# A moving limit of four indirect transfers in flight, and VectorE's side work in attention cut into smaller pieces

### What does this kernel compute?

```python
x = x + attn_a(layernorm(x))   # per-batch matrix and offset, RMS norm
x = x + ffn(layernorm(x))      # pass 0 of the experts
x = x + attn_b(layernorm(x))   # 16 heads of size 8, softmax over the keys
x = x + ffn(layernorm(x))      # pass 1 of the experts

def ffn(x):                    # 8 experts, hidden size 256, two per token
    logits = x @ router_w.T
    top_vals, top_idx = top_k(logits, 2)
    w = softmax(top_vals)
    y[e] = square(relu(x @ w1[e])) @ w2[e]
    return w[0] * y[top_idx[0]] + w[1] * y[top_idx[1]]
```

### What was edited?

Both limits become moving ones. Transfers of even and odd tiles count on semaphores of their own (`sent{b}0`, `sent{b}1`; `back{b}{u}0`, `back{b}{u}1`). Ahead of tile i GpSimd waits for the pair of tile i - 2 alone, so four transfers are in flight at most, as before. Whoever waited for one semaphore waits for both. In attention, `scale_piece(4)` goes from kk 0 to kk 4 of g = 2, `late_norm` from kk 0 and 1 to kk 4 and 5, and the steps from the two largest logits to the marks are cut in halves over kk 15, 0, 1, 2, 4 and 5, `batch_weights` going from 5 to 7. In GpSimd's program `split_out(b + 1, 1)` comes ahead of `early_rows`.

```diff
 def load_lines(f, b):
-                sp.wait_ge(G_(f"sent{b}"), 16 * SEND * (f + 1))
+                for odd in range(2):
+                    sp.wait_ge(G_(f"sent{b}{odd}"), 16 * SEND // 2 * (f + 1))
...
 def send(f, b, first=0, last=TPB):
                 for i in range(first, last):
-                    if i > first and i % 2 == 0:
-                        pl.wait_ge(G_(f"sent{b}"), 16 * (SEND * f + 2 * i))
+                    if i >= first + 2:
+                        pl.wait_ge(G_(f"sent{b}{i % 2}"), 16 * (SEND // 2 * f + 2 * (i // 2)))
                     for k in range(2):
                         pl.indirect_dma_start(xs[b], bass.IndirectOffsetOnAxis(ap=dest[:, b, k, i:i + 1], axis=0),
-                                              hbs[:, b, i, :], None).then_inc(G_(f"sent{b}"), 16)
+                                              hbs[:, b, i, :], None).then_inc(G_(f"sent{b}{i % 2}"), 16)
 def fetch(f, b, i):
-                if i % TPK == 2:
-                    pl.wait_ge(G_(f"back{b}{i // TPK}"), 16 * (TPB * f + 4))
-                elif i == TPK:
-                    pl.wait_ge(G_(f"back{b}0"), 16 * TPB * (f + 1))
+                if i >= 2:
+                    pl.wait_ge(G_(f"back{b}{(i - 2) // TPK}{i % 2}"),
+                               16 * (TPK * f + 2 * ((i - 2) % TPK // 2 + 1)))
...
                 for sent in ((0, 1), (), (2, 3), ())[b]:
-                    pl.wait_ge(G_(f"sent{sent}"), 16 * SEND * (f + 1))
+                    for odd in range(2):
+                        pl.wait_ge(G_(f"sent{sent}{odd}"), 16 * SEND // 2 * (f + 1))
...
             def mix_results(b, u, k):
-                pl.wait_ge(G_(f"back{b}{u}"), 16 * TPB)
+                for odd in range(2):
+                    pl.wait_ge(G_(f"back{b}{u}{odd}"), 16 * TPK)
...
+                if project:
+                    split_out(b + 1, 1)
                 if 1 <= b <= EARLY and g == 2:
                     early_rows(1, b - 1)
-                if project:
-                    split_out(b + 1, 1)
...
             def add_results(f, b, u, parts=(0, 1)):
-                dve.wait_ge(G_(f"back{b}{u}"), 16 * TPB * (f + 1))
+                for odd in range(2):
+                    dve.wait_ge(G_(f"back{b}{u}{odd}"), 16 * TPK * (f + 1))
...
-                elif g == 2 and kk == 0:
+                elif g == 2 and kk == 4:
                     scale_piece(b, 4, mv[:, 0:TPB], rs[:, 0:TPB])
                     dve.sem_inc(G_("scale_ready"), 1)
                 elif g == 2 and kk == 15:
                     dve.wait_ge(*max_taken("logits", b))
-                    largest_two()
+                    largest_of(0, TPK)
                 elif g == 3 and kk == 0:
-                    link(chosen_two())
+                    link(largest_of(TPK, TPB))
+                    largest_apart()
                 elif g == 3 and kk == 1:
+                    chosen_of(0, TPK)
+                elif g == 3 and kk == 2:
+                    link(chosen_of(TPK, TPB))
+                    link(chosen_numbers())
+                elif g == 3 and kk == 4:
                     if b:
                         dve.wait_ge(G_("places_early"), b)
-                    mark_two().then_inc(G_("both_early"), 1)
+                    link(mark_chosen())
                 elif g == 3 and kk == 5:
+                    marks_ahead().then_inc(G_("both_early"), 1)
+                elif g == 3 and kk == 7:
                     batch_weights(1, b)
...
-                if G == NG and kk < 2:
-                    late_norm(kk)
+                if G == NG and kk in (4, 5):
+                    late_norm(kk - 4)
```

More of the change, by code:

```diff
@@ L656, in fetch @@
                                           bass.IndirectOffsetOnAxis(ap=dest[:, b, k, i:i + 1], axis=0)
-                                          ).then_inc(G_(f"back{b}{i // TPK}"), 16)
+                                          ).then_inc(G_(f"back{b}{i // TPK}{i % 2}"), 16)
             def fetch_start(f, b):
@@ L1398, in rows_apply, with largest_of, largest_apart, chosen_of @@
                 ins.then_inc(G_("rows_ready"), 1)
-            def largest_two():
[L1401 to L1404, removed]
+            def largest_of(first, last):
+                for i in range(first, last):
+                    ins = dve.max(m8b[:, i, :], lgb[:, i, :])
+                return ins
+            def largest_apart():
+                dve.tensor_tensor(d2[:], m8b[:, :, 1], m8b[:, :, 0], ALU.subtract).then_inc(G_("d2_ready"), 1)
+            def largest_two():
+                link(largest_of(0, TPB))
+                largest_apart()
+            def chosen_of(first, last):
+                for i in range(first, last):
+                    ins = dve.max_index(ixb[:, i, :], m8b[:, i, :], lgb[:, i, :])
+                return ins
+            def chosen_numbers():
+                return dve.tensor_copy(ixfb[:], ixb[:, :, 0:2])
             def chosen_two():
[L1407 to L1410, removed]
+                link(chosen_of(0, TPB))
+                return chosen_numbers()
             def batch_top_two(f, b, parts=(0, 1, 2)):
@@ L1425, in mark_two, with mark_chosen @@
             def mark_two():
+                link(mark_chosen())
+                return marks_ahead()
+            def mark_chosen():
                 io = iota[:, 0:E].rearrange("p (o e) -> p o e", o=1).broadcast_to([P, TPB, E])
@@ L1431, in mark_two, with marks_ahead @@
                 n = TPB * E
-                link(dve.tensor_tensor(marks[:, E:E + n].rearrange("p (t e) -> p t e", e=E), hot[:, 0], hot[:, 1], ALU.add))
+                return dve.tensor_tensor(marks[:, E:E + n].rearrange("p (t e) -> p t e", e=E), hot[:, 0], hot[:, 1], ALU.add)
+            def marks_ahead():
+                n = TPB * E
                 marked = marks[:].bitcast(F32)
```

4 lines of the change are left out of this document (2 added, 2 removed).

### What did one profiled run look like?

The page is one execution under the profiler, slowest core; times in us unless marked ns, Lnnn a source line. Parts: engine busy times, 40 slices in busy tenths (PEclk is TensorE's granted clock), DMA queues, the critical chain, the costliest instruction groups (busy, mean ns, idle before and its releaser), DMA issues.

```text
span 1181.6 us, 23171 instructions
## 1 busy us (share of the span) xinstructions
PE 956.0 (81%) x8466; PEld 535.1 (45%) x8466; DVE 913.8 (77%) x1938; ACT 723.5 (61%) x1429; POOL 476.1 (40%) x703
## 2 busy tenths in 40 slices
PE   2852887395899999999998999999999999995820
PEld 2341787393333434344343443343343333995820
DVE  6488774456999999789888999988999995674431
ACT  4130343251399988678786889786889889453310
POOL 2026555655544656115510415720411212436563
PEclk9765899696599999699897999897999999998865
DMA  6441434257100122100121110131110001442531
GB/s 225 129 134 41 121 116 131 74 165 256 32 19 5 57 92 76 39 2 5 56 92 39 50 37 9 35 127 43 45 47 7 14 7 52 135 128 79 146 115 55
DMA packets 96497, 89.80 MB, mean 76 GB/s; under 512 B 17021, under 2 KB 79616, under 8 KB 96258
## 3 DMA queue, kind: packets, MB, share of 16 engines
q1 hardware_dynamic: 88194, 71.54, 19.1%
q0 software_dynamic: 8192, 16.79, 5.0%
HBM read 44.98 MB, written 43.25 MB: 75 GB/s over the span
## 4 chain that ended last, share of the span: by engine, by line
PE 41%; DVE 29%; POOL 10%; issue 9%; DMA 7%; ACT 3%; SPq 0%; DVEq 0%; POOLq 0%
DVE mxp L1630 20%; PE acc L2123 15%; PE six L2082 9%; POOL hbs L655 4%; PE misc L2082 4%; POOL xs L645 4%; DMA hbs<-yd,dest 3%; POOL SC L655 2%; PE six L2044 2%; ACT PB L1168 2%; DMA SC<-yd,dest 2%; PE six L2095 2%; DMA xs<-hbs,dest 1%; PE six L1915 1%; PE six L1851 1%
## 5 line engine op out<-in xcount | busy, mean ns | idle before, releaser
L1630 DVE TENSOR_REDUCE mxp<-six 128x2 f32<-128x1024 f32 x512 | 593.0, 1217 | 48.0 <-PE six L2095 45.4
L1168 ACT ACTIVATE PB<-six 128x512 f32<-128x512 f32 x688 | 388.4, 598 | 72.9 <-PE six L2082 42.3
L2123 PE MATMUL acc<-PB,Vg 128*32 128x256 f32 x3920 | 329.3, 409 | 13.1 <-ACT SC L1155 13.1
L2095 PE MATMUL six<-K,Q 32*128 32x512 f32 x1024 | 275.4, 536 | 17.9 <-DVE mxp L1630 17.3
L2082 PE MATMUL six<-Q,K 32*128 32x512 f32 x688 | 282.9, 517 | 0.0
L1168 ACT ACTIVATE PB<-misc 128x512 f32<-128x512 f32 x336 | 201.0, 598 | 60.3 <-PE misc L2082 35.4
L2082 PEld LDWEIGHTS six<-Q,K 32*128 32x128 f32 x688 | 112.9, 189 | 155.8 <-ACT PB L1168 91.5
L2082 PE MATMUL misc<-Q,K 32*128 32x512 f32 x336 | 174.1, 518 | 0.0
L645 POOL DMA_INDIRECT xs<-hbs,dest x128 | 125.6, 982 | 96.0 <-DMA xs<-hbs,dest 33.1
L1065 ACT ACTIVATE PB<-PB 128x512 f32<-128x512 f32 x96 | 58.8, 612 | 136.9 <-DVE PB L1501 136.8
L2123 PEld LDWEIGHTS acc<-PB,Vg 128*32 128x32 f32 x3920 | 79.5, 110 | 136.8 <-issue 87.8
(11 more groups left out here) (325 smaller groups left out, 1040.4 us busy)
## 6 DMA issues: line engine op xcount, KB each, us to landing
yd<-PB SPq DMA_DIRECT2D x40, 256.0 KB, 4.9
kq<-parts SPq DMA_DIRECT2D x16, 512.0 KB, 3.1
K<-kq SPq DMA_DIRECT2D x16, 512.0 KB, 3.7
Q<-kq SPq DMA_DIRECT2D x16, 512.0 KB, 4.5
xs<-turned SPq DMA_DIRECT2D x4, 1472.0 KB, 12.6
K<-xs SPq DMA_DIRECT2D x20, 256.0 KB, 5.2
Q<-xs SPq DMA_DIRECT2D x20, 256.0 KB, 4.9
kq<-parts SPq DMA_DIRECT2D x16, 256.0 KB, 3.2
```

The source lines that it names most:

```text
L1168: act.activation(PB[:, s % 3, j, :], scores, ACT.Exp).then_inc(G_("act_taken"), 1)
L1630: dve.reduce_max(dst, taken_slot("max", s, i).rearrange("p (a n) -> p a n", a=2), AX.X).then_inc(G_("max_taken"), 1)
L2095: ins = pe.matmul(slot[:, c * BLK:(c + 1) * BLK], Q[rows, G % NG, t * P:(t + 1) * P], K[rows, G % NG, th * BLK:(th + 1) * BLK], start=True ...
L2123: ins = pe.matmul(acc[RB * j:RB * (j + 1), n], Vg[:, G % 2, t, j, :], PB[:, s % 3, j, n], start=(t == 0 and half == 0), stop=(t == TPB - 1 ...
```

### What were the times without the change?

| | us |
|---|---|
| median of 3 runs | 1173.79 |
| lowest and highest run | 1173.37, 1184.6 |
| the profiled execution | 1183.41 |
| its span, first to last instruction | 1181.6 |

### Did it help?

New time over old: 0.960, so faster.

The changed kernel takes 1130.7 us in the median of 10 runs (1119.7 to 1141.7), the kernel before 1173.8 beside it. The ratio is 0.960, with a 95% interval from 0.955 to 0.964: faster, by 43 us between the medians. The profiled execution took 1125.9 us.

A forecast was written before the change was run, and what follows sets the result against it. GpSimd's waits for its own indirect transfers were taken to bound head and tail, VectorE and TensorE attention. From the 1173.8 us median, 37.5 for the window and 3 for attention came off: 1133 us, range 1117 to 1148.

The forecast's parts named there:

- Ordinary waits disappear, landing does not grow with depth: Send and fetch: three steps, 3.75 us, cover landings of 2.2 and 2.6 us, leaving only the 0.30 us gap.
- Tail 22.2 us: After attention: GpSimd's 15 waits of 34.3 us shrink to plain gaps and two kept waits, gaining 22.2 us.
- wait for kept lines: Sign of being wrong: fetch(1,3) waits for the last store of results; a cover of some 3 us was expected.
- Head 15.3 us: Ahead of attention: GpSimd's 9 waits of 21.8 us shrink to plain gaps and one kept wait, gaining 15.3 us.
- the rival that the projections eat it: Batch 0's projections up to the first maxima set attention's start, so 15 us are lost: 1148 us, chance 0.08.
- Kept waits beside loads, 3.8 us each: fetch(0,0), fetch(1,0), fetch(1,1): waits beside direct loads of lines stay, the middle between 2.6 and 5.06 us.
- The rival by which the loads hold the whole window: All 5.06 us stay at three fetches, 4 to 10 us less gain: 1141 us, chance 0.15.
- Loads hold nothing, at 1122 us: Rival: fetches pass between load packets, kept waits near zero, 11 us more gain; chance 0.08.
- Added waits at zero: About twenty second-semaphore waits in load_lines, fetch_start, mix_results and add_results cost 0; bound 0.30 us each, 6 us.
- Attention 9 us in its own execution: VectorE's moved pieces in attention gain 9 us in the profiled execution, from -3 to 20.
- the term of `late_norm`: Attention: moving it to steps 4 and 5 gains half of a 7.0 us half-clock loss, between 0 and 7.
- Only 3 of the 9 us against the median: Attention's clock need not repeat with every run, so only 3 us of its gain count against the median.

The follow-up runs named there:

- depth_two: The changed kernel with pair i waiting for pair i - 1, so two transfers in flight in place of four; 1242.4 us, ratio 1.056.
- the window alone: The kernel before with only the moving limits of send and fetch, VectorE's pieces and GpSimd's order as before; 1135.3 us, ratio 0.969.
- pieces_only: The changed kernel, but GpSimd drains its transfers ahead of tiles 2, 4 and 6 as before, on the two semaphores; 1180.0 us, ratio 1.006.

### Why was the prediction right, and which steps missed?

Forecast 1133 us with a range from 1117 to 1148, measured 1130.7. The mechanism held; the sizes of two terms did not. Point by point:

- **Ordinary waits disappear, landing does not grow with depth: right for nearly all of them.** In fetch(1,3) of after the sixteen transfers start from 1094.79 to 1113.54 us, 18.75 in all, where 18.8 stood in the prediction. For the last two fetches, fetch(1,2) and fetch(1,3), the landing times of after (min, median, max) are

```profile
DMA to landing us min/median/max: 2.5/2.6/4.5
```

With two in flight it is 2.5 us in the median (fetch(1,3) of `depth_two`), with six 2.7. But single transfers land later than the 3.75 us that the window covers, also away from the loads: fetch(1,2) waits three times, 1.5 us above its plain gaps, where the prediction had nothing.

- **Tail 22.2 us: right.** From the start of fetch(1,0) to the last issue it was 129.6 us and is 106.7, 22.9 less (23.1 with the window alone). In part that is luck: 2.5 us less than I took were kept beside the loads, and most of it went into the 1.5 us of fetch(1,2) and a send(1,3) whose issues stood a little further apart. No wait for kept lines appeared ahead of fetch(1,3).
- **Head 15.3 us: right.** From send(0,2) to fetch(0,1) 80.6 us became 64.6, 16.0 less, and attention starts 16.5 us closer to the first send. So the rival that the projections eat it is out.
- **Kept waits beside loads, 3.8 us each: too high.** In after the idle time ahead of fetch(1,1)'s third and fourth pair is 0.66 and 2.31 us, 2.4 above two plain gaps of 0.30, and fetch(0,0) and fetch(1,0) keep 2.4 and 2.7. That is the lower of my two ends (2.6): pair 2 slips out and pair 3 waits. It makes some 4 us over three places, of which head and tail together show 1.4 in the end. The rival by which the loads hold the whole window is out.
- **Loads hold nothing, at 1122 us: out.** The traces with four in flight keep 2.4 to 2.7 us a place, and the one with six shows a transfer that lands in 5.8 us beside the loads against 2.7 in the median. What brings the time of this rival is a window deep enough to cover the hold, not its absence. With the rule of the Trainium skill behind it ("DMA: Bandwidth & Descriptors", Queues, rings and completion order) that each engine takes turns between queues packet by packet, these landings do not agree as far as I had drawn it out: with the DMA engines busy all the time, the fetch lands some 3 us later, turns or not.
- **Added waits at zero: right in place, but my bound was wrong.** I had 0.30 us for each at most. On GpSimd a second wait ahead of a transfer costs 0.49 us where one of the two is still open. The change puts none there within a batch; had it drained on two semaphores it would have been slower than before, as `pieces_only` is.
- **Attention 9 us in its own execution: the term of `late_norm` was mis-sized.** I took half of the 7.0 us of the half clock. Measured in the profiled pair: 9.5 us in G = 4 (21.87 + 29.22 down to 19.98 + 21.63), since the stretch went away as a whole and not by half. `scale_piece` gave 3.7 and 3.6 us, where I had 2.5 twice, and the routing halves nothing, where I had 0.5. That is 17 us in place of 9, and 8 of the 11 us by which the profiled execution (1125.9) lies under the sum (1137); 1.5 more are the earlier first send, the rest head and tail. Over the fourteen profiles the pieces are worth 4.4 + 2.7 + 2.7 = 9.8 us in the mean and nothing for the routing: the 9 us were near the mean and too small for the one profiled, whose stretch at half clock was the longest of seven.
- **Only 3 of the 9 us against the median: too small, as far as it can be told.** Pieces on top of the window are worth 4.6 us by the medians (1135.3 to 1130.7) and 11 by the ratios (0.969 to 0.960, whose intervals just meet); without the window 5. The first send, 1.5 us earlier in after, was not in the sum; it starts between 87.7 and 90.6 us in the other runs and belongs to no edit.

The window was sized at 37.5 us against the median and measured at 39.3 (36 by the ratio). The pieces were sized at 3 and measured at 5 to 11. That the sum comes within some 2 us of 1130.7 is closer than it deserves: the median of the kernel before alone moved by 6 us between the measurements, and the kept waits were too large by 4 us while waits that the prediction had left out took over half of that back.

### What carries over to other kernels?

A limit of transfers in flight that is kept by draining costs at every drain the landing time and a gap, less one issue: here 2.2 + 0.3 - 1.25 = 1.2 us for sends and 2.6 + 0.3 - 1.25 = 1.6 for fetches, by the rows. A moving limit costs nothing as soon as the steps between a pair and the pair that waits for it are longer than a landing. Size that depth by the longest landing beside other traffic, not by the median: 3.75 us covered 2.6, and only 6.25 us covered the 5.8 beside the loads. Give an issue that will have to wait one semaphore to wait for and no second, and read short differences in attention from half groups over several profiles, since one stretch at half clock is worth 9 us here and comes and goes between executions.

### What was not expected of the hardware?

- A wait of GpSimd on a semaphore reached long ago, ahead of another wait that is not reached, adds 0.49 us (1.52 to 2.01 us idle), at 3 drains a batch 17.4 us in head and tail together. Waits that are all reached, seven of them ahead of fetch(1,2), add nothing to the 0.30 us gap.
- The same instructions ran at a granted clock of 0.50 or 1.00 in different executions: in G = 0, 27.99 us in three profiles of fourteen and 18.7 to 23.2 in the others; in G = 4, half clock for nothing to 23.9 us behind the same 8 us of TensorE work. What decides it is open.
- Moving `late_norm` by four steps made the second half of G = 4 last 21.62 to 21.65 us in all seven profiles where it had been 20.3 to 29.2 in seven others. The best case was lost with the bad ones, and the mean gained. TensorE was busy for 7.1 to 7.2 of the 8 us around its start in place of 6.0, but that this is the reason was not tried.
